# TensorE's histogram and rank programs: unrolled columns written as inner loops with register addresses

## The diff under test

The four columns of a group become an inner loop of TensorE's own program in three places (histogram, one-hot transposes, rank counts and gathers). Addresses that were constants now depend on the loop's register. So that one register address can reach all banks, the four PSUM tensors become one. Semaphores that were raised once a group are raised once a column, and the waits of VectorE and ScalarE on them become `i * 4 + 4`. The work and its order stay.

```diff
--- before.py
+++ after.py
@@ -139,8 +139,9 @@
         x1_d = nc.dram_tensor("x1_by_edge", (ZROW + 1 + EP, D), F32).ap()
 
 
-        pairs = [ctx.enter_context(nc.psum_tensor(f"banks{2 * i}{2 * i + 1}", [P, 1024], F32)) for i in range(4)]
-        bank = [pairs[i // 2][:, (i % 2) * 512:(i % 2 + 1) * 512] for i in range(8)]
+        psum = ctx.enter_context(nc.psum_tensor("banks", [P, 8 * 512], F32))
+        bank = [psum[:, i * 512:(i + 1) * 512] for i in range(8)]
+        pairs = [psum[:, i * 1024:(i + 1) * 1024] for i in range(4)]
         pmask, pfirst, pend = bank[3][:, 0:256], bank[3][:, 256:512], bank[2][:, 0:256]
 
 
@@ -1070,7 +1071,7 @@
                     rk.do(V.tensor_tensor(pair(rlo), bank[k][:, :], pair(rhi), ALU.subtract))
                 rk.wait()
                 dve.sem_inc(s_rc, 1)
-                dve.wait_ge(s_g, i + 1)
+                dve.wait_ge(s_g, i * 4 + 4)
                 dve.sem_inc(tick, 1)
                 for j in range(4):
                     g = bank[5 + j // 2][:, (j % 2) * NB_COL:(j % 2 + 1) * NB_COL]
@@ -2194,7 +2195,7 @@
                 nroot[0] += ROUNDS
 
             def copy_transposed(i, b):
-                act.wait_ge(s_ohT, i + 1)
+                act.wait_ge(s_ohT, i * 4 + 4)
                 act.sem_inc(tick, 1)
                 for k in range(2):
                     last = A.activation(ohaT[b][:, 2 * k:2 * k + 2, :].rearrange("p j n -> p (j n)"),
@@ -2207,7 +2208,7 @@
             with act.Fori(0, nd) as k:
                 for b in range(2):
                     i = k * 2 + b
-                    act.wait_ge(s_ru, i + 1)
+                    act.wait_ge(s_ru, i * 4 + 4)
                     act.sem_inc(tick, 1)
                     for m in range(2):
                         last = A.activation(rhi[1 - b][:, 2 * m:2 * m + 2, :].rearrange("p c n -> p (c n)"),
@@ -2365,14 +2366,17 @@
 
             def count_group(i, b):
 
+                high = oh_hi[b].rearrange("p j n -> p (j n)")
+                low_ = [t.rearrange("p j n -> p (j n)") for t in oh_lo]
                 pe.wait_ge(s_ohi, i + 1)
-                for j in range(4):
-                    pe.wait_ge(s_oh, i * 4 + j + 1)
+                pe.sem_inc(tick, 1)
+                with pe.Fori(0, 4) as j:
+                    pe.wait_ge(s_oh, j + (i * 4 + 1))
                     pe.sem_inc(tick, 1)
                     for k in range(2):
                         for h in range(2):
-                            last = M.matmul(bank[2 * k + h][:, 0:HH], oh_hi[b][:, j, k * P:(k + 1) * P],
-                                            oh_lo[k][:, j, h * HH:(h + 1) * HH], start=False, stop=False)
+                            last = M.matmul(bank[2 * k + h][:, 0:HH], high[:, bass.ds(j * (2 * P) + k * P, P)],
+                                            low_[k][:, bass.ds(j * HB_COL + h * HH, HH)], start=False, stop=False)
                     last.then_inc(s_ohu, 1)
 
             with pe.Fori(0, NG // 2) as m:
@@ -2393,17 +2397,19 @@
                 last = M.matmul(bank[b][:, :], ident_h[:, :], zh[:, :], start=True, stop=True, skip_group_check=True)
             chunk = lambda c: bank[c // 2][:, (c % 2) * NB_COL:(c % 2 + 1) * NB_COL]
 
+            psum16 = psum[:, :].bitcast(F16)
+            flat = lambda t: t.rearrange("p j n -> p (j n)")
+
             def rank_transposes(i, b):
 
                 pe.wait_ge(s_oh, i + (T + 1))
                 pe.wait_ge(s_eq, i + (1 if isinstance(i, int) else 0))
                 pe.sem_inc(tick, 1)
-                for j in range(4):
+                with pe.Fori(0, 4) as j:
                     for c in range(NA_CH):
-                        n = (j % 2) * AW + c * P
-                        last = M.transpose(bank[2 + j // 2][:, :].bitcast(F16)[:, n:n + P],
-                                           ohas[b][:, j, c * P:(c + 1) * P], ident_h[:, :])
-                last.then_inc(s_ohT, 1)
+                        last = M.transpose(psum16[:, bass.ds(j * AW + (2 * 1024 + c * P), P)],
+                                           flat(ohas[b])[:, bass.ds(j * AW + c * P, P)], ident_h[:, :])
+                    last.then_inc(s_ohT, 1)
                 for j in range(4):
                     last = M.transpose(bank[4 + 3 * b][:, j * P:(j + 1) * P],
                                        kcol[:, b, j:j + 1].to_broadcast([P, P]), ident[:, :])
@@ -2413,21 +2419,22 @@
 
                 pe.wait_ge(s_rc, i + 1)
                 pe.sem_inc(tick, 1)
-                for j in range(4):
+                with pe.Fori(0, 4) as j:
                     for c in range(NA_CH):
-                        last = M.matmul(chunk(c), ohas[b][:, j, c * P:(c + 1) * P], ohbs[b][:, j, :], start=False,
-                                        stop=j == 3, skip_group_check=True)
-                last.then_inc(s_ru, 1)
+                        last = M.matmul(chunk(c), flat(ohas[b])[:, bass.ds(j * AW + c * P, P)],
+                                        flat(ohbs[b])[:, bass.ds(j * NB_COL, NB_COL)], start=False,
+                                        stop=True, skip_group_check=True)
+                    last.then_inc(s_ru, 1)
                 pe.wait_ge(s_ohTc, i + 1)
                 pe.wait_ge(s_gu, i + 1)
                 pe.sem_inc(tick, 1)
-                for j in range(4):
-                    g = bank[5 + j // 2][:, (j % 2) * NB_COL:(j % 2 + 1) * NB_COL]
+                with pe.Fori(0, 4) as j:
+                    g = psum[:, bass.ds(j * NB_COL + 5 * 512, NB_COL)]
                     for c in range(NA_CH):
                         for m, part in enumerate((rhi, rlo)):
-                            last = M.matmul(g, ohaT[b][:, j, c * P:(c + 1) * P], part[b][:, c, :],
+                            last = M.matmul(g, flat(ohaT[b])[:, bass.ds(j * AW + c * P, P)], part[b][:, c, :],
                                             start=c == 0 and m == 0, stop=c == NA_CH - 1 and m == 1)
-                last.then_inc(s_g, 1)
+                    last.then_inc(s_g, 1)
 
             def column_row(n):
                 pe.wait_ge(s_trw, n)
```

## What the kernel has to compute

```python
x = _layernorm(x + _L0_gnn_ref(x, src, dst))            # 10 steps of degree-normalised propagation
x = _layernorm(x + _L1_gnn_ref(x, edge_index, ...))     # attention, 4 heads, softmax over edges of one src
x = _layernorm(x + _L2_gnn_ref(x, ..., src, dst, edge_type_86))   # relational messages, 86 relations, 16 bases
x = _layernorm(x + _L3_gnn_ref(x, edge_weight, edge_index))       # segment_sum(x[src] * w, dst) + x
```

## The kernel as it stood

| | before |
|---|---|
| median of three runs | 3692.43 us |
| profiled execution, its own time | 3688.75 us |
| its span | 3686.8 us |
| instructions | 24646 |
| TensorE busy (matmul) | 572.3 us, 16% of the span, 3578 matmuls |
| VectorE busy | 2054.7 us, 56% |
| ScalarE busy | 574.5 us, 16% |
| GpSimd busy | 1761.2 us, 48% |
| histogram matmuls (L2374) | 784, from 31.0 to about 455 us |
| rank matmuls (L2404, L2408, L2418, L2428) | from 927 to about 1146 us |

### One profiled run, no edit

One profiled execution on the slowest core, in us unless ns is written; L12 is line 12 of the kernel. 1 busy time (PEld: TensorE's weight loads), 2 busy tenths in 40 slices (PEclk: granted clock), 3 DMA queues, 4 the chain that ended last, 5 costly groups with the idle time before them and its releaser, 6 DMA issues.

```text
span 3686.8 us, 24646 instructions
## 1 busy us (share of the span) xinstructions
PE 572.3 (16%) x3578; PEld 344.9 (9%) x3578; DVE 2054.7 (56%) x3756; ACT 574.5 (16%) x1342; POOL 1761.2 (48%) x1893
## 2 busy tenths in 40 slices
PE   1116700000163000000001021220232333000000
PEld 0003300000053000000001011210111111000000
DVE  2005778873068744554699455059554455767552
ACT  1006801110021000000001002331221222000000
POOL 6770067777700134654566772650234322344666
PEclk7558955555587555555555555555555555555555
DMA  5000022220000120222211100110000000110000
GB/s 173 13 13 0 0 74 74 75 79 19 14 1 0 42 24 7 24 27 17 81 23 31 45 11 2 7 73 0 4 4 5 5 4 4 39 6 5 8 8 8
DMA packets 78885, 96.52 MB, mean 26 GB/s; under 512 B 45888, under 2 KB 70640, under 8 KB 76920
## 3 DMA queue, kind: packets, MB, share of 16 engines
q0 software_dynamic: 53664, 20.91, 5.8%
q1 hardware_dynamic: 25176, 75.21, 5.4%
HBM read 38.06 MB, written 60.81 MB: 27 GB/s over the span
## 4 chain that ended last, share of the span: by engine, by line
issue 34%; DVE 25%; POOL 7%; another core or an unknown queue 7%; PE 5%; DVEq 3%; ACT 3%; DMA 3%; ACTq 0%; POOLq 0%; SPq 0%
POOL ring L724 3%; POOL cring L465 2%; DVE YW L1187 1%; DMA cring<-sums_by_list,cidx 1%; DVE RB L1187 1%; DVEq L2098 1%; DVE SW L1307 1%; PE banks L2585 1%; DVE SW L1315 1%; DVE SW L1341 1%; PE banks L2535 1%; PE banks L2542 1%; DVE SW L2098 1%; POOL out_dram L481 1%
## 5 line engine op out<-in xcount | busy, mean ns | idle before, releaser
L490 POOL DMA_INDIRECT SW<-node_table,srci x196 | 221.0, 1127 | 265.4 <-DMA node_table<-RB 202.7
L481 POOL DMA_INDIRECT out_dram<-ring,ridx x196 | 205.0, 1046 | 191.0 <-DVE ridx L2081 132.1
L844 POOL DMA_INDIRECT out_dram<-z4w,oidx x98 | 96.2, 982 | 400.6 <-ACT oidx L2341 370.9
L947 DVE TENSOR_SCALAR YW<-YW,b_d 128x784 f16<-128x784 f16 x196 | 82.5, 421 | 287.9 <-remote 209.3
L490 POOL DMA_INDIRECT XD<-in_x_dram,xdi x196 | 197.5, 1008 | 62.6 <-issue 62.6
L490 POOL DMA_INDIRECT XS<-in_x_dram,xsi x196 | 187.5, 957 | 82.0 <-issue 62.9
L2374 PE MATMUL banks<-YW 128*128 128x392 f16 x784 | 159.8, 359 | 266.9 <-issue 193.0
L465 POOL DMA_INDIRECT cring<-sums_by_edge,cidx x56 | 52.8, 943 | 273.6 <-DVE cidx L1498 248.6
L465 POOL DMA_INDIRECT cring<-sums_by_list,cidx x128 | 123.9, 968 | 121.2 <-issue 80.3
L2139 ACT ACT_TABLE_LOAD x42 | 53.9, 1283 | 687.8 <-DVEq L1002 612.1
L2456 PE MATMUL banks<-tl,dcar 128*128 128x32 f32 (+1 forms) x14 | 4.4, 404 | 851.7 <-DVEq L1297 664.9
(11 more groups left out here) (615 smaller groups left out, 3473.9 us busy)
## 6 DMA issues: line engine op xcount, KB each, us to landing
nx<-in_x_dram SPq DMA_DIRECT2D x10, 625.0 KB
YW<-in_x_dram SPq DMA_DIRECT2D x10, 625.0 KB
out_dram<-nx SPq DMA_DIRECT2D x10, 625.0 KB
out_dram<-YW SPq DMA_DIRECT2D x10, 625.0 KB
sums_by_list<-RB SPq DMA_DIRECT2D x2, 1800.0 KB
sums_by_edge<-RB SPq DMA_DIRECT2D x1, 3528.0 KB, 9.8
sums_by_list<-RB SPq DMA_DIRECT2D x2, 1600.0 KB
XS<-in_x_dram,xsi POOLq DMA_INDIRECT x196
```

The source lines that it names most:

```text
L481: pool.indirect_dma_start(out=table, out_offset=off, in_=ring_row(h, j, w), in_offset=None, bounds_check=limit, oob_is_err=False).then_inc ...
L490: pool.indirect_dma_start(out=dest[:, t * w:(t + 1) * w], out_offset=None, in_=table, in_offset=bass.IndirectOffsetOnAxis(ap=idx[:, t:t + ...
L844: pool.indirect_dma_start(out=out[:, :], out_offset=bass.IndirectOffsetOnAxis(ap=oidx[:, b, t:t + 1], axis=0), in_=oring[b][:, t * D:(t + ...
L947: V.tensor_scalar(oh_lo[0][:, j, :], iota_w, col(b_d), None, ALU.is_equal)
```

## On the chip

Slower: a run takes 4.4% more time than it did.

The change made the kernel slower: 3853.25 us (median of ten runs, 3833.52 to 3861.71) against 3686.53 us (ten runs, 3671.58 to 3703.97), a ratio of 1.0441 with a 95% interval of 1.0411 to 1.0471. That is 167 us more. The forecast was 3456 us.

A forecast was written before the change was run, and what follows sets the result against it. The prediction took TensorE, starved of instructions by refetched long loop bodies, to bound histogram and rank phase: 3692 - 178 (histogram) - 58 (rank phase) gave about 3456 us, range 3400 to 3530.

The forecast's parts named there:

- a long unrolled body fetched anew in each round: Histogram and rank phase on TensorE: unrolled bodies of 32 and about 136 matmuls are refetched each round; short ones stay resident.
- the gain of 178 us: Histogram: ends near 250 us, so GpSimd goes on about 298 us instead of 476.5, 178 us earlier.
- TensorE lacked instructions there, and not operands: Histogram and rank phase, while GpSimd issues indirect DMAs: TensorE is short of instructions, as in 92 matmuls in 245 us.
- The relation loop of 16 matmuls: Later short loop, taken as entered with the same gathers running, yet doing 4 matmuls in 0.66 us and 12 in 0.64.
- 4.5 us a group instead of 3.8: Histogram: time for each of 49 groups when fed, with the new loop overhead, against 3.8 us without it.
- The path: GpSimd idles 202.69 us until the node table, made from the histogram, lands at 476.5 us; an earlier histogram moves it.
- 161 us instead of 219: Rank phase: 14 groups at 11.5 us each make 161 us instead of 219, a gain of 58 us.
- The addition of 3 us a group: Rank phase: estimated cost of register addresses, 3 us more on 8.5 us a group, from transposes at 165 against 66 ns.
- The way to a slower kernel that the prediction named: Inner-loop jumps refetch the body, starvation stays, register work adds some 90 us: 3780 us; chance of slower 0.09.

## Review

### Why the prediction was wrong

**What bounds TensorE while GpSimd gathers.** The prediction read the slow stretches (92 matmuls in 245 us) as a long unrolled body fetched anew in each round, and took a short body for the cure. This step failed, and the gain of 178 us with it. With the gathers held back until the histogram was done, the same unrolled body ran 783 matmuls in 188 us; with them and with loops of four matmuls, TensorE did only 69 in 245 us. The gathers cause the slowness, and a short loop does not escape it. The code packets of the kernel before said so beforehand. Of the 40 and 5 on its two instruction queues, four arrived between 30 and 215 us and none between 215 and 455 us, a stretch in which 694 of the histogram's 784 matmuls ran, more than 20 of the loop's 24 rounds: no round fetched its body anew there. From 45 to 290 us, the slow stretch, three arrived, before the change and after it alike, and from 215 to 554 us none in the changed kernel. The Trainium skill, in Runtime: NRT & Kernel Launch, section Instruction fetch mechanics, ties a stall to a taken branch whose target is outside the window of code that the engine holds; by that rule, with the equal packet counts, no stall of this kind was there to be removed.

The prediction also held that TensorE lacked instructions there, and not operands. The rows of the kernel before do not bear that out. In its slow stretch each column's first weight load starts 0.11 us after VectorE has finished the one-hot of that same column, the 16th in these rows:

```profile
131.62 0.42 DVE L947 TENSOR_SCALAR YW<-YW,b_d 128x784 f16<-128x784 f16 x1 [10.44 <-remote]
131.96 0.42 DVE L948 TENSOR_SCALAR YW<-YW,b_s 128x784 f16<-128x784 f16 x1
...
132.49 0.14 PEld L2374 LDWEIGHTS banks<-YW 128*128 128x128 f16 x2 [10.41 <-issue]
```

VectorE in turn had waited 10.44 us for a release by TensorE. VectorE may be four columns ahead, so that release is the one of the 12th column, whose matmuls stand at 88 us in the trace, 43 us earlier. By these records the two engines wait for each other there, and what is late is TensorE's release. Why gathers make it late is open. In the changed kernel VectorE is three columns ahead in that stretch, and TensorE's weight loads come 1.40 us apart with their operands ready.

**The evidence that was leant on.** The relation loop of 16 matmuls, which was not starved at 2400 us, was said to have the same gathers beside it. It had indirect DMAs of another kind: writes, at most four in a row with copies between them, as GpSimd's timeline of the kernel before shows.

```profile
2398.50 0.99 POOL L753 DMA_INDIRECT attention_table<-ring,aidx  x1 [0.31 <-issue]
...
2400.77 0.21 POOL L748 COPY aidx<-qi 128x4 int32<-128x4 int32 x1
2400.90 0.30 POOL L749 COPY ring<-YW 128x128 f32<-128x128 f32 x1
2402.05 0.99 POOL L753 DMA_INDIRECT attention_table<-ring,aidx  x1 [0.85 <-POOL ring L749]
```

The changed kernel runs this loop as before, 4 matmuls in 0.66 us and 12 in 0.64 us. So two things set it apart from the histogram, the length of its body and the kind of DMA beside it. The forecast picked the length. That writes in short bursts do no harm was seen here, but not tested by itself.

**The price of the loops in the histogram.** Forecast: 4.5 us a group instead of 3.8. Measured: 5.85 us instead of 3.75, an addition of 2.1 us where 0.7 was forecast. The forecast priced register addresses and had no term of its own for the jump. Count, compare with branch, and the next wait's value take 32, 207 and 120 ns for every column, and with half the jumps in the histogram the group took 5.05 us, so each jump with what hangs on it costs 0.40 us. TensorE's own time for a group went from 2.81 to 5.85 us: four jumps are 1.6 us of that, which leaves 1.4 us for the register addresses and the waits' values. It had about 1 us of slack a group under ScalarE; the loops took that and 2.1 us more, and TensorE became the engine that sets the pace. VectorE's idle time ahead of its one-hots is now put down to TensorE's matmuls, 219.9 us of it.

**The path.** That the histogram's end decides when GpSimd may gather from the node table, and that this moves all that follows, was right; the way it moved was not: those gathers began at 575.8 us instead of 476.5, 99 us later and not 178 us earlier. With the histogram's loop alone the kernel took 3785.24 us, 101 us more.

**The rank phase.** Forecast: 161 us instead of 219. Measured: 288 us. The addition of 3 us a group was too small. It came from transposes alone, 165 ns with a register address against 66 ns without, and the two were not alike: the granted clock was 0.50 of full speed (1.2 GHz) at the first, in the relation loop, and 1.00 where 16 transposes take 1.06 us, which gives the second. That a run of four with register addresses takes about 0.7 us at full clock too was luck. The 12 jumps a group had no term; at the histogram's price of 0.40 us they would be 4.8 us, an estimate. Measured: once the gathers were over, 882 matmuls in the last 172 us of the phase, 68 to a group, are 13.3 us a group, where 746 in its last 91 us were 8.3 before; and the stretch under gathers, which was to vanish, stayed (60 matmuls in 94 us, 73 before). With the rank loops alone the kernel took 3752.66 us, 67.5 us more. One group in the timeline of the changed kernel, where three of its four stages carry a jump after every four or eight matmuls:

```profile
1150.37 0.68 PE L2410 MATMUL banks<-ident_h,YW 128*128 128x128 f16 x4 [0.39 <-issue]
1151.46 0.74 PE L2410 MATMUL banks<-ident_h,YW 128*128 128x128 f16 x4 [0.41 <-issue]
1152.53 0.78 PE L2410 MATMUL banks<-ident_h,YW 128*128 128x128 f16 x4 [0.33 <-issue]
1153.27 1.11 PE L2414 MATMUL banks<-ident,kcol 128*128 128x128 f32 x4
1154.26 4.08 PE L2424 MATMUL banks<-YW 128*128 x16
1158.44 4.09 PE L2435 MATMUL banks<-SW 128*128 128x256 f16 x32
```

and one of the kernel before:

```profile
1096.65 1.91 PE L2418 MATMUL banks<-YW 128*128 128x256 f16 x16 [1.43 <-DVEq L1072]
1098.39 3.66 PE L2428 MATMUL banks<-SW 128*128 128x256 f16 x32
1101.89 1.06 PE L2404 MATMUL banks<-ident_h,YW 128*128 128x128 f16 x16
1102.78 0.60 PE L2408 MATMUL banks<-ident,kcol 128*128 128x128 f32 x4
```

The 16 transposes took 1.06 us and now take four parts about 1.1 us apart; the 16 counts take 4.08 us instead of 1.91. The 32 gathering matmuls, eight to a jump, lose least, 4.09 us against 3.66: the more work a round holds, the better its jump hides behind it.

The clock is not the cause here either, though it was lower, 0.85 against 0.98 of full speed over those last stretches. In the group shown it stood at 0.50 while the 16 counts ran. In the group from 1268.88 to 1281.94 us it was at 1.00 throughout, and that group takes as long, 13.1 us. Its counts come in four parts too, about 1.0 us apart:

```profile
1273.52 0.68 PE L2424 MATMUL banks<-YW 128*128 x4
1274.54 0.65 PE L2424 MATMUL banks<-YW 128*128 x4 [0.34 <-issue]
1275.57 0.65 PE L2424 MATMUL banks<-YW 128*128 x4 [0.38 <-issue]
1276.57 0.67 PE L2424 MATMUL banks<-YW 128*128 x4 [0.34 <-issue]
```

**The other side.** The way to a slower kernel that the prediction named, starvation that stays and register work on top, is what happened, at 167 us and not the 90 us given for it. Its detail, that each jump fetches the body again, is not what the packets show.

The main cause of the outcome, stated outright: the inner loops' own instructions on TensorE's sequencer made TensorE the slowest engine of both stages. With the four loops written out and all the rest of the change kept, the kernel took 3685.73 us, against 3684.63 us of the kernel before and 3853.25 us with the loops. In the histogram about half of what they add is a jump of 0.40 us for every four matmuls; how the price divides in the rank phase was not measured.

### What to carry to other kernels

A loop around four matmuls of 0.18 us each doubled TensorE's own time for them here, from 2.81 to 5.85 us for 16. It costs time as soon as it takes more than the engine's slack; give a round more work until it hides the loop, as the eight gathering matmuls of a round here nearly do. Before blaming the length of a program for an engine's idle time, look whether code packets arrive in the stretch where the loop runs, and what else runs only in the slow stretches; one run with that neighbour held back settles it. When another stretch is used as the healthy case, check that the neighbour there does the same thing, not only that it is busy.

### What the runs showed of the hardware that was not expected

- While GpSimd issued gathers one every 1.25 us, TensorE and VectorE together did one column of four matmuls in 11 us instead of 0.94. With no gathers, and the DMA engines at 77 GB/s from other transfers, it ran at full pace. ScalarE showed no such slowness in its own work: once released, its operations followed each other every 0.29 us in the same stretch. What in the chip ties TensorE to the gathers is open.
- In that state the looped kernel's times come in steps of 0.70 us: the loop's instructions last 0.70 us each, where they last 32, 120 and 207 ns otherwise. The unrolled kernel's do not: its semaphore increments last 51 ns.
- Holding the gathers back made the histogram 240 us shorter and the kernel 19 us longer: the gathers, moved beside VectorE's work, took 1.45 us each instead of 1.25 us, the next ones began 26 us later than before, and the rank phase, which began at 871 us and ran mostly beside gathers, ended near 1164 us instead of 1146. The overlap that starved TensorE had been worth what it cost.
